# Four blocks of a transformer on eight cores: three head buffers, a padded third attention and an earlier start of some work of VectorE

### What does this kernel compute?

```python
x = x + layernorm(attn0(layernorm(x)))   # 16 heads of 8, all 2048 tokens, no mask, f32
x = x + layernorm(moe(layernorm(x)))     # latent attention (4 heads of 32), shared FFN, 8 experts, top 2
x = x + layernorm(attn1(layernorm(x)))   # rotary, 16 heads of 8, causal window of 64
x = x + layernorm(ffn1(layernorm(x)))    # int32 weights dequantised, silu, 128 -> 512 -> 128

def attn0(x):                            # relative bias is added after the softmax
    attn = softmax(q @ k.T * 128 ** -0.5) + bias
    return layernorm_eps_1e_3(attn @ v) * gamma + beta
def attn1(x):
    mask = (0 <= i - j) & (i - j <= 64)
    return softmax(where(mask, q @ k.T * 8 ** -0.5, -1e30)) @ v @ w_proj.T
```

### What does the change do?

It does the following, in the order of the program:

- The first query part is projected, split and stored ahead of key parts 1 to 3; its load is issued once it is stored, that of the first keys once all key parts are. The value products of groups 2 and 3 (L607) stand ahead of the first scores.
- The head buffers are cut into three pairs of 128x512; a load waits for the scores three passes back, not two. `wproj` (now 128x128, padded) is loaded in four parts.
- The first carried items of group 0 are placed one step earlier; the own columns of XT are copied by DVE into a contiguous place that the four query products read.
- The bias of all heads but the last is added to a group's output after its fifth run. In `finish_group` means are subtracted while POOL makes the root, and gamma, beta and the residual are folded into `scalar_tensor_tensor`.
- Behind the loop the last group's turn, keys and maxima come one to two tiles earlier. DVE adds the probabilities of tiles 12 to 14, so that two products of sums are left where there were four, and the sums come ahead of the last values.
- Third attention: the values and a pattern of ones are padded so that head 4g+j lands on rows 8g to 8g+8 of stripe j, and all four g add up in one 128x128 area; two reciprocals of 128 columns instead of four of 256, one projection product per tile instead of four.
- `keep_warm` 14 becomes 7, 20 becomes 29. The usual case of the range check is the branch that stands first; what is behind the loop is in both branches of PE.

```diff
-WEIGHT_LOADS = 16
+WEIGHT_LOADS = 15
-WINDOW_SUMS = (((4, 5), (4, 5), (6, 7), (6, 7)), ((0, 1), (0, 1), (2, 3), (2, 3)))
+WINDOW_SUMS = ((4, 5), (0, 1))
+PARTS_ORDER = ((0, 0), (1, 0), (0, 1), (0, 2), (0, 3), (1, 1), (1, 2), (1, 3))
-TURN_AT, KEYS_AT, MAXIMA_AT = (7, 0), (7, 1), ((9, 0), (9, 1), (10, 0), (10, 1), (11, 0), (11, 1))
+TURN_AT, KEYS_AT, MAXIMA_AT = (5, 1), (6, 0), ((8, 0), (8, 1), (9, 0), (9, 1), (10, 0), (10, 1))
+        safe_k = [SK[0][:, 0:BANK], SK[1][:, 0:BANK], SK[0][:, BANK:HALF]]
+        safe_q = [SQ[0][:, :], SQ[1][:, :], SK[1][:, BANK:HALF]]
...
-            sp.wait_ge(s_scr, 10 * 16)
-            for i in range(2):
-                load_heads(i)
+            sp.wait_ge(s_first, 2 * 16)
+            load_heads(0, keys=False)
+            sp.wait_ge(s_scr, 8 * 16)
+            load_heads(0, queries=False)
+            load_heads(1)
             for q in range(1, NQ):
                 store_parts(1, q, s_rest)
...
-                    sp.wait_ge(f_st, 2 * STEPS * (i - 1))
+                    if i >= buffers:
+                        sp.wait_ge(f_st, 2 * STEPS * (i + 1 - buffers))
                     load(i)
...
-                    last = T_.matmul(bk[0:KN, 0:NT], WQ3[:, KN * h:KN * (h + 1)], own_columns, start=True, stop=True)
+                    last = T_.matmul(bk[0:KN, 0:NT], WQ3[:, KN * h:KN * (h + 1)], XT[:, BANK:BANK + NT], start=True, stop=True)
...
                 scores_until(1)
-                if first_values:
-                    values_of(2)
-                    values_of(3)
                 scores_until(3)
...
+                pe.wait_ge(l_add, 2)
+                latent_sums(late_probs, 7, True, False)
+                pe.wait_ge(l_p, 2 * C)
+                latent_sums(lprobs[:, (C - 1) % RING], 7, False, True).then_inc(l_sum, 1)
+                latent_values(C - 1, 6, EARLY, C - 1).then_inc(l_pv, 1)
...
-            keep_warm(14, bank_a(A_at["xw"]))
-            free_banks(A_at["h"], D_at["z"])
+                keep_warm(7, bank_a(A_at["xw"]))
...
+                        for kind, bk in enumerate(WINDOW_SUMS[a]):
+                            if g < 3:
+                                same_tile(kind, bk, False)
+                            for j in range(4):
+                                T_.matmul(banks[32 * j:32 * (j + 1), bk, 0:WIN], weights(kind, a, j), before[:, WIN * j:WIN * (j + 1)], start=False, stop=False)
+                            if g == 3:
+                                last = same_tile(kind, bk, True)
...
-                keep_warm(20, banks[:, 1, :])
+                    keep_warm(29, banks[:, 1, :])
...
                 statistics_of(lambda c: O[:, c - a, :], tiles)
-                inverse_deviation(tiles, 1e-3, True)
-                link(normalise_tiles(O, XN, 0))
-                link(v.tensor_tensor(made, made, row(0, GC), ALU.mult))
-                link(v.tensor_tensor(made, made, row(1, GC), ALU.add))
+                inverse_sent(tiles, 1e-3)
+                for c in range(GC):
+                    last = v.scalar_tensor_tensor(XN[:, c, :], O[:, c, :], mv[:, a + c, 0:1], rows[:, 0, :], ALU.subtract, ALU.mult)
+                link(last)
+                inverse_back()
+                for c in range(GC):
+                    last = v.scalar_tensor_tensor(XN[:, c, :], XN[:, c, :], rstd[:, a + c:a + c + 1], rows[:, 1, :], ALU.mult, ALU.add)
...
+                if r % RUNS == RUNS - 1:
+                    base_but_last_head(r // RUNS)
...
-            for n, (a, first, end) in enumerate(((0, 0, 2), (0, 2, 4), (1, 0, 2), (1, 2, 4))):
-                part = slice(P * first, P * end)
-                sums, weights = WINDOW_SUMS[a][first]
-                dve.wait_ge(w_pv, n + 1)
-                if n:
-
-                    dve.wait_ge(w_y, n)
-                link(v.reciprocal(winv[:, part], banks[:, weights, part]))
-                v.tensor_tensor(yturned[a][:, part], banks[:, sums, part], winv[:, part], ALU.mult).then_inc(w_y, 1)
+            for a in range(QT):
+                sums, weights = WINDOW_SUMS[a]
+                dve.wait_ge(w_pv, a + 1)
+                link(v.reciprocal(winv[a], banks[:, weights, 0:P]))
+                v.tensor_tensor(yturned[a], banks[:, sums, 0:P], winv[a], ALU.mult).then_inc(w_y, 1)
```

More of the change, by code:

```diff
@@ L329, in four_blocks @@
                                                         sem("general_max_turned"), sem("general_max_rows"), sem("general_max_stored"))
-        f_load = [sem(f"head_loaded{b}") for b in range(2)]
+        f_load = [sem(f"head_loaded{b}") for b in range(3)]
         w_load = [sem(f"general_head_loaded{b}") for b in range(2)]
@@ L589, in _ @@
             pe.wait_ge(s_w0, 16)
-            project("k", 0, 1)
+            project(0, 1)
             turn_x(2)
-            project("k", 1, 1)
+            project(0, 0)
             turn_x(3)
[L594 to L598, removed]
+            for q in range(1, NQ):
+                project(q, 1)
+            for q in range(1, NQ):
+                project(q, 0)
             def values_of(g):
@@ L795, in bias_step, with main_loop @@
                     last.then_inc(s_bias, 1)
-            def main_loop(scores, tile_of, first_values=False):
+            def main_loop(scores, tile_of):
                 sent = [0]
@@ L846, in _ @@
+            pe.wait_ge(s_wide, 1)
+            safe = pe.value_load(narrow[0:1, 0:1], min_val=0, max_val=1)
+            with pe.If(safe):
+                main_loop(scores, lambda s, j: STEPS * j + s)
+                behind_loop()
+            with pe.Else():
                 pe.wait_ge(s_vd, 2)
@@ L868, in _ @@
                 main_loop(general_scores_of, lambda s, j: 2 * s + j // 2 + C // 2 * (j % 2))
[L869 to L890, removed]
@@ L893, in _ @@
[L893 to L916, removed]
@@ L918, in _ @@
-            for t in range(EARLY + 1):
-                if t < EARLY:
-                    latent_scores(2 * t)
-                    latent_scores(2 * t + 1)
-                last_group((t, 0))
-                if t >= 1:
-                    latent_values(t - 1, 4, 0, EARLY - 1)
-                last_group((t, 1))
-            pe.wait_ge(l_parts, 2)
-            pe.wait_ge(l_p, 2 * EARLY)
-            for h in range(H2):
-                last = turn_maxima(banks[:, h, :], h)
-            last.then_inc(l_turn, 1)
@@ L955, in _ @@
-            pe.wait_ge(s_warm, 1)
-            keep_warm(10, banks[:, 0, :])
-            pe.wait_ge(l_out, 1)
-            bk = fill_d(D_at["proj"])
-            for t in range(T):
-                last = T_.matmul(bk[:, P * t:P * (t + 1)], OT[:, P * t:P * (t + 1)], WT[:, WO, :], start=True, stop=True)
-            last.then_inc(s_fd, 1)
-            keep_warm(16, banks[:, 0, :])
-            pe.wait_ge(s_tok2, 1)
-            own_transposes(A_at["x2"], lambda t: XNo[:, t, :], T)
-            pe.wait_ge(s_da, A_at["x2"] + 1)
@@ L978, in down @@
-            def down(e):
-                w2 = WT[:, DOWN, :] if e == 0 else eT[:, e - 1, 2, :]
-                pe.wait_ge(s_dd, up_at(e) + 1)
-                bk = fill_d(down_at(e))
-                for t in range(T):
-                    last = T_.matmul(bk[:, P * t:P * (t + 1)], hT[e % 2][:, P * t:P * (t + 1)], w2, start=True, stop=True)
-                last.then_inc(s_fd, 1)
-            for e in range(NE + 2):
-                if e <= NE:
-                    up(e)
-                if e >= 1:
-                    down(e - 1)
@@ L1004, in _ @@
-            last.then_inc(s_fa, 1)
-            keep_warm(14, bank_a(A_at["xw"]))
-            free_banks(A_at["h"], D_at["z"])
-            def same_biases(pair):
-                for q in (2 * pair, 2 * pair + 1):
-                    T_.matmul(banks[:, q, :], ident16[:, :], near[:, 0:P].unsqueeze(1).to_broadcast([P, 4, P]), start=True, stop=False)
-            def same_scores(a):
-                for q in range(4):
-                    part = slice(32 * q, 32 * (q + 1))
-                    last = T_.matmul(banks[:, q, :], kT[part, P * (a + 1):P * (a + 2)], qmask[part, :, P * a:P * (a + 1)], start=False, stop=True)
-                    if q % 2:
-                        last.then_inc(w_st, 1)
@@ L1022, in before_scores @@
-            def before_scores(pair):
-                for q in (2 * pair, 2 * pair + 1):
-                    T_.matmul(banks[:, 4 + q, :], ident16[:, :], near[:, P:P + QT * WIN].rearrange("p (a n) -> p a n", a=QT).unsqueeze(2).to_broadcast([P, QT, 4, WIN]),
-                              start=True, stop=False)
-                for a in range(QT):
-                    for q in (2 * pair, 2 * pair + 1):
-                        part = slice(32 * q, 32 * (q + 1))
-                        last = T_.matmul(banks[:, 4 + q, 4 * WIN * a:4 * WIN * (a + 1)], kT[part, P * a:P * (a + 1)], qmask[part, :, P * a:P * a + WIN],
-                                         start=False, stop=(a == QT - 1))
-                last.then_inc(w_st, 1)
@@ L1097, in _ @@
-            last.then_inc(w_topt, 1)
```

(62 more changed lines are left out.)

506 lines of the change are left out of this document (315 added, 191 removed).

### What did one profiled run look like?

How to read it: one execution, slowest core, us unless ns; L and a number is a source line. 1 busy time by engine, 2 the same in 40 slices (tenths; PEclk the granted TensorE clock), 3 DMA queues, 4 the chain that set the end, 5 groups by cost and what they waited for, 6 DMA issues and landing times.

```text
span 650.7 us, 11614 instructions; the slowest of 8 cores (638.2 to 650.7 us)
## 1 busy us (share of the span) xinstructions
PE 591.3 (91%) x4667; PEld 218.4 (34%) x4667; DVE 403.7 (62%) x854; ACT 514.9 (79%) x600; POOL 32.4 (5%) x36
## 2 busy tenths in 40 slices
PE   2679899899999899999999999999999899879974
PEld 1332234232332222333322233333233344446453
DVE  5510236775547798846369884636989657378363
ACT  3659799899998699999999999999999753312423
POOL 4340000000100000001000000100000010000000
PEclk9979799999999799999999999999999999999998
DMA  7655135452221222222222222222222000000000
GB/s 220 204 139 137 59 104 161 122 130 66 82 73 44 85 79 83 67 65 84 66 80 75 83 72 65 81 67 82 68 89 72 2 1 1 1 2 1 1 4 10
DMA packets 25932, 47.59 MB, mean 73 GB/s; under 512 B 2864, under 2 KB 5168, under 8 KB 25744
## 3 DMA queue, kind: packets, MB, share of 16 engines
q1 hardware_dynamic: 25584, 46.51, 24.8%
q10 hardware_dynamic: 288, 0.26, 0.1%
HBM read 42.24 MB, written 4.52 MB: 72 GB/s over the span
## 4 chain that ended last, share of the span: by engine, by line
PE 31%; ACT 15%; issue 12%; DVE 9%; POOL 1%; POOLq 0%; DVEq 0%
PE banks L687 14%; ACT ring L1237 14%; PE banks L659 10%; DVE stats L1384 1%; DVE XF L1847 1%; PE banks L724 1%; PE banks L563 1%; PE banks L753 1%; POOL rstd L1362 1%; PE banks L1076 1%; DVE XT L1794 1%; DVE XNo L1420 0%; DVE mv L1387 0%; DVE latent_q L1519 0%; PE banks L1000 0%
## 5 line engine op out<-in xcount | busy, mean ns | idle before, releaser
L1237 ACT ACTIVATE ring<-banks 128x1024 f32<-128x1024 f32 x488 | 453.6, 1078 | 31.6 <-PE banks L659 30.2
L687 PE MATMUL banks<-ring,VAUG 128*32 128x512 f32 x1952 | 263.5, 612 | 0.0
L659 PE MATMUL banks<-head_q,head_k 32*128 32x512 f32 x1024 | 173.2, 500 | 20.9 <-DMA head_q<-q_parts 11.5
L659 PEld LDWEIGHTS banks<-head_q,head_k 32*128 32x128 f32 x1024 | 74.3, 184 | 189.5 <-ACT ring L1237 119.3
L687 PEld LDWEIGHTS banks<-ring,VAUG 128*32 128x32 f32 x1952 | 38.8, 109 | 60.8 <-issue 53.7
L1256 ACT ACTIVATE ring<-banks 128x640 f32<-128x640 f32 x32 | 20.8, 701 | 21.6 <-PE banks L880 21.6
L1362 POOL TENSOR_TENSOR rstd<-spread,minus_half 128x4 f32<-128x4 f32 (+1 forms) x13 | 12.9, 995 | 470.2 <-DVE spread L1396 470.2
L1665 DVE COPY acc_sb<-banks 128x512 f32<-128x512 f32 x24 | 16.6, 690 | 31.4 <-PE banks L687 31.4
L1522 DVE TENSOR_REDUCE group_max<-banks 128x1 f32<-128x512 f32 x36 | 24.9, 692 | 17.1 <-PE banks L753 16.3
L1674 DVE TENSOR_REDUCE added<-banks 128x108 f32<-128x432 f32 (+1 forms) x24 | 13.3, 553 | 24.5 <-PE banks L724 24.5
L1182 ACT ACTIVATE dev<-spread 128x4 f32<-128x4 f32 (+2 forms) x10 | 2.0, 203 | 28.0 <-DVE spread L1396 22.3
(11 more groups left out here) (299 smaller groups left out, 627.3 us busy)
## 6 DMA issues: line engine op xcount, KB each, us to landing
head_k<-k_parts SPq DMA_DIRECT2D x64, 256.0 KB
head_q<-q_parts SPq DMA_DIRECT2D x64, 256.0 KB
eT<-in_table SPq DMA_DIRECT2D x1, 1536.0 KB, 11.4
eT<-in_ew SPq DMA_DIRECT2D x4, 384.0 KB, 6.7
X<-in_x SPq DMA_DIRECT2D x4, 256.0 KB, 5.9
k_parts<-KP SPq DMA_DIRECT2D x4, 256.0 KB, 3.2
k_parts<-XN SPq DMA_DIRECT2D x4, 256.0 KB, 3.3
q_parts<-QP SPq DMA_DIRECT2D x4, 256.0 KB, 6.7
```

The source lines that it names most:

```text
L659: last = T_.matmul(banks[:, 2 * (m % 3) + y, :], SK[b][rows_of, P * s:P * (s + 1)].bitcast(F32R), SQ[b][rows_of, :].bitcast(F32R), start=T ...
L687: last = T_.matmul(banks[32 * j:32 * (j + 1), 6 + r % 2, part], VAUG[:, tile, h // RUN, first:first + 32], held[j // 2][:, BANK * (j % 2) ...
L1237: A.activation(ring[:, u % RING, 2 * BANK * x_:2 * BANK * (x_ + 1)].rearrange("p (a n) -> p a n", a=2), banks[:, 2 * (m % 3):2 * (m % 3) + ...
```

### How fast was the old version?

| | |
|---|---|
| time, median of 3 (lowest, highest) | 653.32 us (652.25, 658.02) |
| the profiled execution: its own time, its span | 652.51 us, 650.7 us |
| spans of the 8 cores | 638.2 to 650.7 us |
| the loop, first to last scores | 36.5 to 513.4 us |

### What happened to the run time?

Run time went down by 3.0%.

The changed kernel takes 635.22 us (median of 4; 633.66 to 636.15), against 655.67 us for the kernel before (median of 4; 652.25 to 667.93). The ratio is 0.9703, 95% interval 0.9641 to 0.9764: 3% faster. The profiled execution took 635.63 us, its slowest core's span is 633.5 us.

What follows compares the result with a forecast made beforehand. TensorE and ScalarE, both near full, bound the attention loop; behind it the chain of TensorE and VectorE handing over single items does. Gains of 17.5 us, some given back, make 653.3 - 16 = 637.3 us, range 630 to 645.5.

Steps and rivals of the forecast that it cites:

- The third attention: Behind the loop: shorter reciprocals, 4 us, and seven warming products fewer, 1.5 us.
- VectorE's four reciprocals of 256 columns in a row becoming two of 128: Third attention: 7.0 us in a row on VectorE become two of about 0.9 us each; 4 us gained.
- seven warming products fewer: Third attention: products of 0.23 us each dropped, giving 1.5 us.
- its two pauses of 1.6 and 1.7 us: Third attention: TensorE's work under the reciprocals keeps its columns and both pauses, so the reciprocals give 4 us.
- Four query products that read strided tokens: Loop: contiguous reads about halve the 852 ns passes, freeing 3 us of TensorE, of which 2 us were taken.
- The third buffer: Loop: removes the other 2.9 us of load waits and some idle time after them; 3 us.
- The start: Before the loop: first queries loaded earlier, 2 us; two value products moved into the load wait, 2 us.
- The last group and the late sums: Behind the loop: early bias and folded row operations, 1 us; fewer sums and an earlier reciprocal, 1.5 us.
- More warming ahead of the last stage: Ahead of the last stage: more warming products give 0.5 us.
- a lower clock as its risk: Loop: denser TensorE work lowers the granted clock; with collisions, 10 us lost and half the tail's gain ends at 656.

### Why was the prediction right, and which of its terms were not?

The forecast was 637.3 us (630 to 645.5), the sum of nine gains of 17.5 us less 1.5; measured were 635.22 us, ratio 0.9703 (0.9641 to 0.9764). The main cause of the gain is not one part but two: the third attention, and the four query products carried inside the loop. With both taken back the kernel took 640.64 us (ratio 0.9846), so they hold about half of the gain. How that half divides is less sure: taken back alone, they lengthen the span of the median core by 4.5 and 4.2 us, and raise the ratio by 0.4 and 0.9%. The total came out near because terms that were too large and too small made up for each other, and that part of the hit is luck.

- **The third attention: 5.5 us forecast, 7.15 measured on the median core (26.75 to 19.6).** The forecast took 4 us from VectorE's four reciprocals of 256 columns in a row becoming two of 128, and 1.5 us from seven warming products fewer. Both came about in size. With products, reciprocals and projection of this stage put back the stage took 24.15 us, 4.55 more than changed, and there VectorE's four reciprocals of 1.76 us followed each other without idle time on all eight cores, so they were the chain; ahead of the products of the values 1.9 us were saved, with the warming products gone and the biases moved. What failed is that TensorE would keep its two pauses of 1.6 and 1.7 us under the shorter reciprocals. Had they stayed, 4 us could not have been won: in the trace before TensorE's products with these pauses took as long as VectorE's row, 9.3 us, and VectorE was idle for 0.1 to 1.0 us ahead of the fourth reciprocal. An estimate: the 7.2 us that the changed kernel takes from the first product of the values to the last projection product, and 3.3 us of pauses, are 10.5 us, against 12.4 before, so about 2 us. The pauses went, since the products became 128 of mostly 128 columns in place of 192 of 64, and with them the idle time, 0.65 us in the median. With a part of the products cut into two of 64 columns again and all else kept, one pause of 0.6 to 1.3 us came back on every core, and now it counted: the stage took 20.8 us. The 4 us came true with the help of a step that the forecast had wrong. And the padding has a price outside this stage, 0.95 us ahead of the router (see the last group).
- **Four query products that read strided tokens: 2 us forecast, 4.4 measured together with their earlier place.** The size of the products was right: 852 ns became 524, eight times, 2.6 us of TensorE. The Trainium skill ("Advanced Engine Details and Errata", SBUF Cachelines) says that an access which goes to another 16-byte line each time is penalised; the 852 and 524 ns agree with it, since neighbouring columns were 512 bytes apart before. But the forecast counted only TensorE's own time. VectorE split these products, and its own exponential stood behind the last of them; TensorE waited 2.0 us for that, and on six of eight cores the granted clock then fell (0.84 in the mean of all between 210 and 220 us). With the strided reads and the old places of these items put back the wait of 2.0 us was back, ScalarE did 35.2 us of work between 200 and 240 us in place of 38.8, and the loop took 470.05 us in place of 465.7, as long as before the change (470.25). Whether the contiguous reads or the places one step earlier do more of it was not tried apart.
- **The third buffer: 3 us forecast, nothing measured.** With two buffers again the kernel took 635.14 us and the median core 629.0 us, 0.2 more than changed. The 2.9 us of load waits behind the first were those of one core in one execution; another core of the same trace had 1.1. The slowest core of the changed kernel has 2.8 us of them with three buffers.
- **The start: 4 us forecast, 2.6 us on the stretch, 1.4 us on the median core when taken back.** The wait for the first load fell from 8.6 to 5.0 us and the value products moved into it as forecast. Part of it shows no more at the end.
- **The last group and the late sums: 2.5 us forecast, 0.65 us lost.** Two costs stood against the gain, and the forecast had neither. First, the early addition of the bias, 0.95 us, was put between VectorE's last take of a sum and the copy that TensorE waits for. That wait went from 0.9 to 1.8 us, and on six of eight cores the clock fell to 1.2 GHz behind it, for 3.5 to 7 us; the same product took 0.47 us in place of 0.30. With the bias moved behind that copy the clock held on all cores and the stage took 58.7 us in place of 61.75, 2.4 us less than before the change. The kernel then took 632.75 us; these 2.5 us less are not clear of the noise, as the median core over four runs is only 0.6 us lower. Second, GpSimd's clearing of the padded values (1.38 us) ran beside VectorE's normalisation ahead of the router, which took 1.63 us in place of 0.68, and TensorE waited 0.95 us longer for it, on all 48 cores of the six kernels that have this clearing and on none of the 32 others. A kernel without both costs was not run. The forecast had named a lower clock as its risk, but expected it from denser work in the loop; it came from an idle time. The Trainium skill ("TensorE: Matmul & The Clock Gate", HAM oscillation) describes this kind of loss, an array that goes idle between groups of products and does the next ones at half the clock; the rows agree with that on the 34 of 64 cores where the clock fell behind the wait of 1.8 us.
- **More warming ahead of the last stage: 0.5 us forecast.** The first layer of the last FFN took 1.6 us in place of 2.85, at the full clock, and the stretch before it became 0.4 us longer, since the 29 products outlast what they wait for: 0.85 us net.

What stays open: with the third attention, the carried items, the start and the two buffers all put back the median core stands at 638.1 us, 6.9 us below the kernel before measured beside it. What was saved ahead of and behind the first products of the third attention (2.6 us), the last layer (1.25 us) and a shorter stretch from the last scores to the router (61.1 against 59.8 us in that kernel) make some 5 us; the rest was not traced to a part.

### What carries over to other kernels?

Where an engine takes part in the steady loop and also does side work, ask what stands behind the side work: the four products took 2.6 us of TensorE too much, and the loop lost 4.4 us, through them and through the exponential that waited behind them and the clock that fell after it. When two engines alternate, add up both chains: here VectorE's four reciprocals and TensorE's products with their pauses were within 1 us of each other, and 4 us could be won only because both became shorter. And before work is put in front of an item that TensorE waits for, check what the wait becomes: 0.9 us more of it cost the stage 2.3 to 3.9 us where the clock fell (61.0 to 62.6 us against 58.7) and 0.95 where it did not.

### What did the runs show of the hardware?

- The clock's fall behind a short wait is a matter of chance and of length: with a longest single wait of 1.8 us at the end of the loop it fell on 34 of 64 cores, with 0.9 us on none of 16, and with one of 2.0 us inside the loop on 24 of 32.
- TensorE paused for 0.6 to 1.7 us, with nothing to wait for that a row shows, in a run of f32 products of 64 columns (four at a time on column tiles, 0.11 us for each four products of two passes): twice in a stream of 192 products in the kernel before (once when the same stream stood in the changed kernel), once with 160, not at all with 128, the columns being the same in all.
- VectorE's reciprocal went by columns: 958 ns for 128 and 1758 for 256 out of PSUM, 2153 for 320 out of SBUF.
- VectorE's normalisation of three 128x128 f32 tiles in SBUF (a tensor_scalar with two operands by row) took 1.63 us beside a memset of 1.38 us on GpSimd, on 48 of 48 cores, and 0.68 us without it, on 32 of 32.
